# Gathered rows in fp32, transposed by TensorE and parted in fp16 halves behind it, in a routed mixture of experts

## The edit

The first stage stores the normalised fp32 rows twice, to xs_rows and to x_rows, and GpSimd makes no halves of them. The gather of a tile takes fp32 rows from x_rows (256 fp32 numbers, the same 1 KB for a row). TensorE transposes them for every tile, four times 128x128 in fp32, between the up projection of the tile before and the down projection of the one before that. ScalarE copies the transposed numbers from PSUM to fp16 (the high half) and VectorE subtracts that from them (the low half). The DMA transposes are gone. GpSimd gathers the weights of the tokens with a lag of 2 tiles in place of 1; the stages of ScalarE are counted with one lag more; VectorE waits for the first gathered rows before it parts the first weights; and sum_squares(1) stands before the transposes of tile 0.

```diff
@@ -130,7 +129,7 @@
         bank = [ctx.enter_context(nc.psum_tensor(f"bank{i}", [P, 512], F32)) for i in range(2)]
         pool6 = ctx.enter_context(nc.psum_tensor("pool6", [P, RB, 512], F32))
         bank += [pool6[:, i, :] for i in range(RB)]
-        firstT = [bank[5 + q].bitcast(F16).rearrange("p (c t) -> p c t", c=4 * DC) for q in range(2)]
+        gT = [bank[4 + q].rearrange("p (c t) -> p c t", c=2 * DC)[:, 0:DC, :] for q in range(2)]
 
         wbuf = [sb(f"wbuf{m}", [P, E + 1, WE], F32) for m in range(2)]
         spare = [w[:, 0, :] for w in wbuf]
...
@@ -179,14 +177,12 @@
         xs = [carve(arena, at, [FT, D]) for _ in range(2)]
         last_slot = [0]
         xs += [carve(wbuf[1][:, E, :], last_slot, [FT, D]) for _ in range(SR - 2)]
-        last_slot = [0]
-        xhl = [carve(wbuf[1][:, E - 1, :], last_slot, [FT, 2 * D], F16) for _ in range(HR)]
         at = [0]
         iota_r = carve(arena, at, [P, NH], F16)
         row1h = [carve(arena, at, [P, NH], F16) for _ in range(NPART)]
         col1h = [carve(arena, at, [NQ, NH], F16) for _ in range(NPART)]
         at = [0]
-        xg = [carve(arena, at, [SUB, 2 * D], F16) for _ in range(2)]
+        xg = [carve(arena, at, [SUB, D]) for _ in range(2)]
         xgT = [carve(arena, at, [2 * DC, SL], F16) for _ in range(2)]
         g = carve(arena, at, [4, 512])
         hh = [carve(arena, at, [HC, SL], F16) for _ in range(2)]
...
@@ -345,9 +339,10 @@
                 sp.wait_ge(norm_done, FT * (c + 1))
                 sp.dma_start(xs_c[c], xs[c % SR]).then_inc(xs_stored[c % SR], 16)
 
-            def store_xh(c):
-                sp.wait_ge(lo_done, c + 1)
-                sp.dma_start(xh_c[c], xhl[c % HR]).then_inc(xh_stored[c % HR], 16)
+            def store_x2(c):
+
+                sp.wait_ge(norm_done, FT * (c + 1))
+                sp.dma_start(x2_c[c], xs[c % SR]).then_inc(x2_stored[c % SR], 16)
 
             load_x(0)
             load_x(1)
...
@@ -360,39 +355,25 @@
                 load_w(1, c - XR, w2_loaded)
                 if c > XR:
                     store_xs(c - XR - 1)
-                    store_xh(c - XR - 1)
+                    store_x2(c - XR - 1)
             load_w(0, B - XR + 1, w1_loaded)
             for c in range(B - XR - 1, B):
                 store_xs(c)
-                store_xh(c)
+                store_x2(c)
                 if c == B - XR - 1:
                     load_w(0, E - 1, w1_loaded)
                 elif c == B - XR:
                     load_w(1, E - 3, w2_loaded)
-            for r in range(HR):
-                sp.wait_ge(xh_stored[r], 16 * (B // HR))
             load_w(1, E - 2, w2_loaded)
             for r in range(SR):
                 sp.wait_ge(xs_stored[r], 16 * (B // SR))
+                sp.wait_ge(x2_stored[r], 16 * (B // SR))
             load_w(1, E - 1, w2_loaded)
             sp.wait_ge(wab_ready, 1)
             with nc.allow_non_contiguous_dma(reason="runs of four weights"):
                 for k in range(K):
                     sp.dma_start(w_rows[k * N:(k + 1) * N, :].rearrange("(c p i) o -> p c (i o)", c=B, p=P),
                                  wab[:, k, :].rearrange("p (c i) -> p c i", i=FT)).then_inc(w_stored, 16)
-
-            def transpose_g(j, u, half):
-                if isinstance(j, int) and j == 0:
-                    return
-                apart(sp, xg_loaded[u], 32 * (half + 1))
-                if later(j):
-                    apart(sp, up_done, 4 * (j - 1))
-                for q in range(SUB):
-                    sp.dma_start_transpose(xgT[u][:, :, q * P:(q + 1) * P], xg[u][:, q, :]
-                                           ).then_inc(xgT_ready[u], 16)
-
-            sp.wait_ge(route_ready, 1)
-            skewed(sp, NJ, [(0, transpose_g)], last=LAST, there=tiles_used(sp))
 
             for c in range(B):
                 for by in f_out:
...
@@ -444,42 +424,21 @@
             nc.gpsimd.memset(keep[:, :, 0:1], 0.0)
             nc.gpsimd.memset(one_e[:, :], 1.0).then_inc(consts_made, 1)
 
-            def halves(c):
-
-                pool.wait_ge(norm_done, FT * (c + 1))
-                if c >= HR:
-                    pool.wait_ge(xh_stored[c % HR], 16 * (c // HR))
-                for h in range(2):
-                    t = slice(2 * h, 2 * h + 2)
-                    last = nc.gpsimd.tensor_copy(xhl[c % HR][:, t, 0:D], xs[c % SR][:, t, :])
-                last.then_inc(hi_done, 1)
-                pool.wait_ge(hi_done, c + 1)
-                for h in range(2):
-                    t = slice(2 * h, 2 * h + 2)
-                    last = nc.gpsimd.tensor_tensor(xhl[c % HR][:, t, D:2 * D], xs[c % SR][:, t, :],
-                                                   xhl[c % HR][:, t, 0:D], ALU.subtract)
-                last.then_inc(lo_done, 1)
-
-            for c in range(B):
-                if c == B - 2:
-
-                    pool.wait_ge(xT_done, 2 * c + 2)
-                    nc.gpsimd.iota(iota_r, pattern=[[1, P], [0, NH]], base=0, channel_multiplier=0, **loose
-                                   ).then_inc(consts_made, 1)
-                halves(c)
+
+            pool.wait_ge(xT_done, 2 * (B - 2) + 2)
+            nc.gpsimd.iota(iota_r, pattern=[[1, P], [0, NH]], base=0, channel_multiplier=0, **loose
+                           ).then_inc(consts_made, 1)
 
             def column(kind, j, q):
                 return bass.IndirectOffsetOnAxis(ap=idx[:, kind, j * SUB + q:j * SUB + q + 1], axis=0)
 
             def gather(j, u, half):
                 if j >= 2:
-                    pool.wait_ge(xgT_ready[u], 32 * half)
+                    pool.wait_ge(xgT_done, SUB * (j - 1))
                 for q in range(SUB):
                     nc.gpsimd.indirect_dma_start(
-                        out=xg[u][:, q, :], out_offset=None, in_=xh_rows, in_offset=column(0, j, q)
+                        out=xg[u][:, q, :], out_offset=None, in_=x_rows, in_offset=column(0, j, q)
                         ).then_inc(xg_loaded[u], 16)
-                if isinstance(j, int) and j == 0:
-                    pool.sem_inc(first_out, 1)
 
             def gather_w(j, u, half):
                 if j == 0:
...
@@ -504,12 +463,12 @@
                         out=xs_rows, out_offset=column(2, j, q),
                         in_=ys[u][:, q, :], in_offset=None, compute_op=ALU.add).then_inc(y_added, 16)
 
-            for r in range(HR):
-                pool.wait_ge(xh_stored[r], 16 * (B // HR))
+            for r in range(SR):
+                pool.wait_ge(x2_stored[r], 16 * (B // SR))
             pool.wait_ge(tables_ready, 1)
             tiles = tiles_used(pool)
             pool.wait_ge(route_ready, 1)
-            skewed(pool, NJ, [(0, gather), (3, scatter), (1, gather_w)], first=NJ - LAST, last=LAST, there=tiles)
+            skewed(pool, NJ, [(0, gather), (2, gather_w), (3, scatter)], first=NJ - LAST, last=LAST, there=tiles)
             pool.wait_ge(y_added, tiles * 32)
             pool.sem_inc(all_added, 1)
 
...
@@ -576,7 +535,7 @@
 
             def sum_squares(m):
                 pe.wait_ge(sq_done, (m + 1) * E)
-                pe.matmul(bank[4][:, m * E:(m + 1) * E], ones32, sq[:, m, :], start=True, stop=True
+                pe.matmul(bank[2 + 5 * m][:, 0:E], ones32, sq[:, m, :], start=True, stop=True
                           ).then_inc(sum_done, 1)
 
             pe.wait_ge(consts_made, 1)
...
@@ -595,21 +554,23 @@
                                      start=(h == 0 and n == 0), stop=(h == NPART - 1 and n == NH - 1))
             last.then_inc(place_done, 1)
 
-
-            pe.wait_ge(norm_done, NT)
-            pe.wait_ge(xg_loaded[0], 32)
-            for q in range(SUB):
-                for dc in range(2 * DC):
-                    last = pe.transpose(firstT[q][:, dc, :], xg[0][:, q, dc * P:(dc + 1) * P], ident16[:, :])
-                last.then_inc(firstT_done, 1)
             sum_squares(1)
+
+            def transpose_g(j, u, half):
+                if not isinstance(j, int) or j >= 1:
+                    pe.wait_ge(xgT_split, SUB * j)
+                pe.wait_ge(xg_loaded[u], 32 * (half + 1))
+                for q in range(SUB):
+                    for dc in range(DC):
+                        last = pe.transpose(gT[q][:, dc, :], xg[u][:, q, dc * P:(dc + 1) * P], ident[:, :])
+                    last.then_inc(xgT_done, 1)
 
             def up(j, u, half):
                 e = pe.value_load(expert[0:1, bass.ds(j, 1)], min_val=0, max_val=E - 1)
                 pe.wait_ge(w_ready, e * 2 + 1)
                 if not isinstance(j, int) or j >= 1:
                     pe.wait_ge(gelu_done, 4 * j)
-                pe.wait_ge(xgT_ready[u], 32 * (half + 1))
+                pe.wait_ge(xgT_split, SUB * (j + 1))
                 for hc in range(HC):
                     o = bank[hc // 2][:, (hc % 2) * SL:(hc % 2 + 1) * SL]
                     for dc in range(DC):
...
@@ -641,7 +602,7 @@
                 last.then_inc(down_done, 1)
 
```

(69 more changed lines are left out.)

## The computation

```python
def layer(x, a, b, w_out, b_out, router_w, w1, w2):      # x: (8, 512, 256), fp32
    ah = jnp.tanh(a)
    y = scan over t of  y[t] = ah * y[t-1] + b * x[t]
    x = _layernorm(x + einsum('btd,ed->bte', y, w_out) + b_out)

    xf = x.reshape(-1, C)                                # 4096 tokens, C = 256, H = 1024, E = 8
    logits = jnp.einsum('nc,ec->ne', xf, router_w)
    probs = jax.nn.softmax(logits, axis=-1)
    top_w, top_i = jax.lax.top_k(probs, TOP_K)           # TOP_K = 2
    top_w = top_w / jnp.sum(top_w, axis=-1, keepdims=True)
    comb = jnp.einsum('nk,nke->ne', top_w, jax.nn.one_hot(top_i, E, dtype=xf.dtype))
    h = jax.nn.gelu(jnp.einsum('nc,ech->enh', xf, w1), approximate=False)
    y = jnp.einsum('enh,ehc->enc', h, w2)
    return _layernorm(x + jnp.einsum('ne,enc->nc', comb, y))
```

## The kernel as it stood

| what | before |
|---|---|
| median of 3 runs | 538.12 us (536.75 to 538.67) |
| the profiled execution, its own time | 539.75 us |
| its span | 537.9 us |
| PE, busy | 459.3 us (85%) |
| DVE, busy | 310.0 us (58%) |
| ACT, busy | 243.9 us (45%) |
| POOL, busy | 328.9 us (61%) |
| mean granted clock of TensorE | 0.927 of full speed |
| tiles of 256 places that were run | 36 |

### Its profile

One profiled execution on the slowest core, in us unless ns is written; L12 is line 12 of the kernel. 1 busy time (PEld: TensorE's weight loads), 2 busy tenths in 40 slices (PEclk: granted clock), 3 DMA queues, 4 the chain that ended last, 5 costly groups with the idle time before them and its releaser, 6 DMA issues.

```text
span 537.9 us, 12415 instructions
## 1 busy us (share of the span) xinstructions
PE 459.3 (85%) x3869; PEld 410.5 (76%) x3870; DVE 310.0 (58%) x661; ACT 243.9 (45%) x378; POOL 328.9 (61%) x286
## 2 busy tenths in 40 slices
PE   4999925479998999999999999999999999999100
PEld 4999924357886888888888888888888888888100
DVE  2588889688986855534543553454355345433083
ACT  3577639875674733324323332432333243232064
POOL 4144532328888787766766777677677767746243
PEclk9999975579998999999999999999999999999755
DMA  8989964332344344534644453354445335432494
GB/s 302 346 275 407 405 260 172 103 23 55 66 78 79 59 72 84 78 65 72 90 66 77 77 81 68 68 90 66 75 74 86 68 69 89 68 62 26 77 387 199
DMA packets 73946, 66.76 MB, mean 124 GB/s; under 512 B 46520, under 2 KB 64448, under 8 KB 73920
## 3 DMA queue, kind: packets, MB, share of 16 engines
q1 hardware_dynamic: 55264, 42.77, 26.2%
q0 software_dynamic: 16128, 18.93, 22.6%
q10 hardware_dynamic: 2528, 4.73, 2.4%
HBM read 34.91 MB, written 22.32 MB: 106 GB/s over the span
## 4 chain that ended last, share of the span: by engine, by line
PE 65%; DVE 10%; ACT 7%; DMA 6%; issue 6%; POOL 5%; ACTq 1%; SPq 0%; POOLq 0%; DVEq 0%
PE pool L638 10%; PE pool L639 10%; PE pool L640 10%; PE bank L619 5%; PE bank L621 5%; PE bank L620 5%; PE pool L621 5%; PE pool L620 5%; PE pool L619 5%; ACT wbuf L782 2%; POOL wsl L490 2%; POOL arena L478 2%; DMA w_rows<-wab 1%; POOL xs_rows L503 1%; DMA arena<-xh_rows,idx 1%
## 5 line engine op out<-in xcount | busy, mean ns | idle before, releaser
L1012 DVE TENSOR_SCALAR arena<-arena,hs 128x512 f16<-128x512 f32 x144 | 70.5, 490 | 158.0 <-ACT arena L749 154.5
L503 POOL DMA_INDIRECT xs_rows<-arena,idx x72 | 117.5, 1632 | 67.5 <-ACT arena L758 48.5
L638 PE MATMUL pool<-wbuf,arena 128*128 x576 | 157.0, 273 | 1.1 <-issue 1.1
L639 PE MATMUL pool<-wbuf,arena 128*128 x576 | 157.0, 273 | 0.0
L640 PE MATMUL pool<-wbuf,arena 128*128 x576 | 157.0, 273 | 0.0
L1014 DVE SCALAR_TENSOR_TENSOR arena<-arena,hs 128x512 f16<-128x512 f32 x144 | 108.2, 752 | 5.2
L490 POOL DMA_INDIRECT wsl<-w_rows,idx x72 | 85.1, 1181 | 33.2 <-issue 21.3
L478 POOL DMA_INDIRECT arena<-xh_rows,idx x72 | 79.9, 1109 | 37.1 <-issue 21.6
L758 ACT ACTIVATE arena<-pool,wsl 128x256 f32<-128x256 f32 x72 | 30.2, 471 | 145.8 <-PE pool L640 145.8
L619 PE MATMUL bank<-arena,wbuf 128*128 128x256 f16 x288 | 81.1, 282 | 7.7 <-DMA arena<-arena 7.0
L621 PE MATMUL bank<-arena,wbuf 128*128 128x256 f16 x288 | 81.1, 282 | 0.0
(11 more groups left out here) (160 smaller groups left out, 594.5 us busy)
## 6 DMA issues: line engine op xcount, KB each, us to landing
wbuf<-L_ffn_w SPq DMA_DIRECT2D x16, 1024.0 KB, 10.5
arena<-L_attn_x SPq DMA_DIRECT2D x8, 512.0 KB, 5.3
xh_rows<-wbuf SPq DMA_DIRECT2D x8, 512.0 KB, 7.8
wbuf<-xs_rows ACTq DMA_DIRECT2D x8, 512.0 KB, 7.6
out<-wbuf SPq DMA_DIRECT2D x8, 512.0 KB, 3.4
xs_rows<-arena SPq DMA_DIRECT2D x4, 512.0 KB, 11.3
xs_rows<-wbuf SPq DMA_DIRECT2D x4, 512.0 KB, 10.4
arena<-xh_rows,idx POOLq DMA_INDIRECT x72
```

The lines of the kernel that those rows point to most:

```text
L503: nc.gpsimd.indirect_dma_start(out=xs_rows, out_offset=column(2, j, q), in_=ys[u][:, q, :], in_offset=None, compute_op=ALU.add).then_inc(y ...
L638: pe.matmul(o, hh[u][:, hc, c], w_hi, start=(hc == 0), stop=False)
L639: pe.matmul(o, hh[u][:, hc, c], w_lo, start=False, stop=False)
L1012: dve.tensor_scalar(hi, g[:, q, :], hs[:, 0:1], None, ALU.mult).then_inc(hh_done, 1)
```

## Expected

TensorE was taken to bound the expert stage. The terms summed as 538.1 + 15.4 + 1 - 7 - 2 - 0.5 + 1.2 = 546.2 us; predicted 546 us, 8 times in 10 between 540.5 and 551.

## Measured

The kernel now needs 1.2% more time.

| what | before | after |
|---|---|---|
| first comparison, median | 537.88 us (536.75 to 538.67) | 544.00 us (543.79 to 545.27) |
| second comparison, another chip, median | 536.54 us (534.60 to 540.21) | 543.56 us (543.45 to 544.04) |
| span of the profiled execution | 537.9 us | 542.3 us |
| busy PE / DVE / ACT / POOL | 459.3 / 310.0 / 243.9 / 328.9 us | 472.5 / 328.7 / 262.7 / 295.7 us |
| packets of the DMA queues, share of q1 | 73946, 26.2% | 35865, 16.8% |

The kernel became slower by 6.1 us in the first comparison, a ratio of 1.0117 (95% interval 1.0096 to 1.0138), and by 7.0 us in the second, 1.012 (1.0072 to 1.0167). The kernel before spreads over 5.6 us in the second comparison, the kernel after over 0.6 us.

What follows compares the result with a forecast made beforehand.

Steps and rivals of the forecast that it cites:

- TensorE bounds the expert stage, and the transposes cost 15.4 us: Expert stage: TensorE is busy throughout, so four fp32 transposes a tile are paid in full, 35 x 0.44 = +15.4 us.
- The copies and subtractions of ScalarE and VectorE are hidden: Expert stage: two copies and two subtractions a tile, 0.8 us on each engine, hidden behind 5.2 us of down projection.
- Early on, +1 us: While weights are still being parted, VectorE is nearly full (9.38 of 10 us), so its added work costs +1 us.
- The DMA transposes' waits are worth 7 us and 2 us of clock: TensorE's three waits for DMA transposes go, -7 us, and the clock's fall after the last goes too, -2 us.
- GpSimd's halves cost the first stage 0.5 us: First stage: the chain runs through TensorE, VectorE and ScalarE, so dropping GpSimd's halves saves little, -0.5 us.
- The experts start 1.2 us later, because VectorE parts the first weights only once the gathered rows are there: Start of the experts: first up projection near 108.7 instead of 107.6 us, +1.2 us, as VectorE waits for gathered rows.
- The strongest way to a faster kernel: Whole kernel: DMA-transpose waits hid 14 us in all, transposes overlap at 0.3 us a tile; 535 us; chance of faster 0.09.

## Looking back

### Why the prediction was right in direction and size, and which of its steps failed

The forecast was 546 us from 538.1, so +8; measured was 544.0 from 537.9, +6.1, and +7.0 on another chip. **The main cause of the slowdown is that TensorE, which is full for the whole expert stage, got four fp32 transposes for every tile: 0.44 us a tile, 15.4 us for 35 tiles, paid in full.** With each transpose made twice the kernel took 560.3 us, 16.3 us more. About 9 us came back. Some 3 us of them came ahead of the experts, because GpSimd no longer slows VectorE (putting its work back alone moved the first up projection by 2.7 us). 4 to 6 us came inside the expert stage, together with the end of the DMA transposes, for which TensorE had waited. A kernel without DMA transposes but with GpSimd's halves, gathered in fp16 and transposed eight times a tile by TensorE, had an expert stage of 400.3 us, as the kernel after; it changed the order of the stages too, so the two are not told apart.

- **TensorE bounds the expert stage, and the transposes cost 15.4 us: right.** The figure was read from four fp32 transposes in the first stage of the kernel before (0.44 us to the next matmul), and after the change the trace shows 0.44 us a tile, the tile going from 10.48 to 10.92 us. The Trainium skill, in "TensorE: Matmul & The Clock Gate", Part 4, gives about 275 ns for a transpose of 128x128 in the context of a kernel, for bf16. The record of a single one here agrees, 273 ns in fp32; but the records overlap, and one costs 0.11 us in a row of them. An estimate from that page's figure, 35 x 4 x 275 ns, would have priced the change at 38.5 us.
- **The copies and subtractions of ScalarE and VectorE are hidden: right in the steady part.** They take 0.38 and 0.42 us each, two of each a tile, and TensorE does not wait for them after 116 us. **Early on, +1 us: too small.** TensorE waited 3.0 us for the low half of tile 1. Its transposes were done by 112.2 us, but VectorE first parted the gelu results of tile 0, up to 114.3 us, and only then subtracted; TensorE's order had no down projection yet to fill the time, and its clock fell to half until about 119 us. That new wait replaces an old one: the kernel before stood 3.26 us at the same place, for a DMA transpose.
- **The DMA transposes' waits are worth 7 us and 2 us of clock: too much in the sum.** With the early term, the expert stage was to give back 8 us. It gave back 6.3 us in one pair of traces and 4.0 us in the other. The waits for DMA transposes, 7.0 and 6.1 us, did go, but the new wait of 3.0 and 3.4 us came in, so only 4.0 and 2.7 us of waiting were saved; the rest is by the traces in part time at half clock. And the kernel before is not the same in every execution: only its first trace has a fall of the clock from 166 to 170 us (granted clock 0.57), behind the third wait. One trace was taken for the kernel.
- **GpSimd's halves cost the first stage 0.5 us: wrong.** The chain of waits named TensorE, VectorE and ScalarE there, and from that GpSimd was taken as free. It sets the length of VectorE's instructions, which no wait shows. In the kernel before, small instructions of VectorE on two tensors took 0.52 to 1.18 us while GpSimd copied and subtracted, and 0.19 to 0.30 us without it. The row numbers for the gathers came at 99.56 us before and at 94.62 us after. With the halves put back alone, unread, they came at 98.91 us and the kernel took 548.7 us, 4.7 us more than without. The Trainium skill, in "VectorE: DVE Perf Modes", section "Two Vector instructions with no wait between them", says that what an instruction of VectorE reads as its second SBUF tensor goes through a read interface shared with GpSimd, and so does what an instruction of one tensor reads in a two-port mode. The trace agrees as far as it goes: two-tensor instructions were stretched, while the reduction of one tensor stayed at 0.19 us and the statistics read from PSUM at 0.42 us. A cast of one tensor was stretched too, from 0.21 to 1.04 us; in which mode it ran, no run here shows.
- **The experts start 1.2 us later, because VectorE parts the first weights only once the gathered rows are there: wrong.** VectorE did wait 4.0 us for them, but that was not what ended last. With GpSimd's halves put back and this wait kept, the first up projection came 8.02 us after the row numbers, just as in the kernel before, so the new order cost nothing there. The rows also landed sooner, 4.8 us after the row numbers in place of 6.0: GpSimd's issue of the second gather took 0.98 us, and 2.01 us in the kernel before, where VectorE parted weights at that time. In the kernel after, the first up projection started at 104.2 us, 3.4 us earlier than before. Of the 4.9 us that VectorE gained, some 1.6 us were lost again: the gathered rows were there at 99.4 us, but ScalarE squared the last weights until 101.1 us, TensorE's sum of the squares stands ahead of its transposes, and these began at 102.0 us.

The last two steps missed by some 4 us together in the one direction, the savings inside the expert stage by 2 to 4 us in the other. So the sum came out nearer than its parts, and that was luck. The strongest way to a faster kernel, 14 us of hidden gains and transposes at 0.3 us a tile, fell on both: the gains were about 9 us, and the price was 0.44 us. But it had named GpSimd slowing VectorE in the routing, which the sum itself put at almost nothing and the run with the halves put back showed.

### What to carry to other kernels

Where an engine is full, price an added operation by the distance between starts of the same operation elsewhere in the trace, times the count: that was exact here, while the record's duration is 2.5 times too long. An engine that no wait names can still be expensive: before calling GpSimd's work free, compare one VectorE instruction's duration while GpSimd runs and while it doesn't. Then follow what the delay reaches: of 4.3 us on VectorE, 2.7 us reached the experts. And take waits at the start of a pipeline from more than one trace if the times of the kernel spread; a wait that is removed there is soon replaced by the next engine in line.

### What the runs showed of the hardware

Four fp32 transposes of 128x128 and eight fp16 ones take the same time on TensorE, 0.44 and 0.45 us from the first start to the next matmul; so splitting rows before or after the transpose makes no difference to TensorE here. VectorE instructions of 32 numbers a partition were stretched up to five times (0.19 to 0.99 us) while GpSimd ran, and those beside the end of a piece of GpSimd's work ended within 0.2 us of it (with the halves put back: 69.47 and 69.44 us, 71.93 and 71.78 us). TensorE's granted clock fell to half (1.2 of 2.4 GHz) behind idle times of 3.0 us (after), 3.8 us (halves put back), 3.3 and 2.7 us (first trace of the kernel before) and 2.2 us (its second trace, 0.50 from 118 to 120 us); it stayed at full behind one of 1.05 us (first trace of the kernel before, at 131.6 us).
